# A two-layer macaron block on one core: the edges of the expert loops re-ordered (early gathers, transposes, result loads and routing steps)

## The chip, the core and the metric

The kernel runs as one program on one core of a Trainium2 chip. A core has five engines that run their own instruction streams and meet at semaphores: TensorE (PE; its weight loads are PEld), VectorE (DVE), ScalarE (ACT), GpSimd (POOL) and SyncE (SP, which here only starts transfers). The metric is the device time of one execution in microseconds.

## The reference

```python
x = x + 0.5 * ffn(layernorm(x))          # first layer, "f0"
x = x + attn(layernorm(x))               # "a": per batch row of 512 tokens, one head of 128
x = x + 0.5 * ffn(layernorm(x))          # second layer, "f1", the same weights
# ffn, 2048 tokens of 512, 16 experts of inner size 128 in 4 groups:
scores = softmax(xt @ router_w + router_b) + router_bias
keep   = the 2 groups with the largest member;  idx = the 2 best experts in them
y = sum over the 2 chosen of score * ((silu(xt@w1+b1) * (xt@w2+b2)) @ w3 + b3)
z = (silu(xt@sw1+sb1) * (xt@sw2+sb2)) @ sw3 + sb3          # shared expert, inner size 256
# attn: softmax(q k^T / sqrt(128)) v @ Wo + bo,  q, k, v = x Wqkv + bqkv
```

## The kernel before, in words

The 2048 tokens are 16 tiles of 128, in four groups g of four. Every engine's program is written out by hand in one order, and all waits are explicit semaphores. Products of float32 data use a high and a low float16 half each ("high parts" by ACT, "low parts" by DVE, three products).

**First layer.** SP loads x by group. DVE takes the statistics of a group (L992), POOL the inverse root (L351), DVE normalizes (L1017); PE transposes each tile (`fill_T`, L650), ACT copies it out of PSUM (L471) and stores the normalized row to memory for the gathers, DVE makes the low part (L974), and PE does the router's small products (L663, L668). `shared_part` runs the shared expert on a group: four gate-up products m = 0..3 (12 matmuls of 512 columns each, L641), then down products for the tiles i (L724 to L731). For the second half f = 1 of the inner size these need ACT's and POOL's work on the last gate-up: a copy (L500), a product (L358), a high part (L486) and a low part (L360). POOL adds each tile to x (L369). ACT and DVE also split the expert weights, 48 pieces of 512 columns (L589 and L983): `PIECES` says after which step ACT takes how many, and DVE takes the last twelve behind the router's index work.

**Routing.** DVE chooses experts for all 16 tiles at once (`route_choose`; ACT's exponential `router_exp`, L564, is in its middle), counts them with PE's help (`prefix`, L748 to L752), makes one-hot matrices (L1184 to L1188), which PE turns into a table of rows (`table`, L762), and `route_index` makes gather and scatter rows from it (L1200, L1201). Tokens of one expert fill blocks of 128 rows; a program always has 47 blocks, and places and blocks that no token fills have an index out of range.

**Experts.** For each block b: POOL gathers 128 rows (L376), PE transposes them (`block_T`, L856), ACT copies (L575), DVE makes the low part (L1229), PE does the gate-up (L872 to L879), ACT a silu (L569), DVE the product (L1217), PE a transpose (L886), DVE two copies (L1222, L1224), PE the down product (L894, L641), DVE copies it out (L1238) and POOL scatters it to a result in memory, `y_d` (L382). `AHEAD` is 3: block b + 2 is transposed while block b is multiplied. The first two transposes stand ahead of the loop, behind the last shared part. The last shared group of the second layer runs behind its expert loop.

**Combine and attention.** SP loads the two results of each tile (`load_results`, L313, 512 KB a tile, into buffers `yin` that other stages have left); ahead of the first it waits until all 47 blocks of each of four ring places are scattered (L307, L308). DVE adds them with the gates (`combine`, L964, L966). In the first layer each group is then normalized and attention runs over the four groups, with the second layer's normalizing between; behind it come the shared parts, router and experts of the second layer, in group order 1, 3, 2, experts, 0, and a last combine whose tiles ACT's queue stores (L625).

## Time and profile before

| | us |
|---|---|
| median of 3 runs (lowest, highest) | 670.03 (669.6, 670.28) |
| the profiled execution, its own time | 667.51 |
| its span, first to last instruction | 665.6 |
| PE busy | 553.4 (83%) |
| DVE busy | 479.8 (72%) |
| POOL busy | 322.7 (48%) |
| ACT busy | 229.7 (35%) |
| granted TensorE clock, mean | 0.943 |

The span is what the trace shows; the 1.9 us up to the execution's own time lie outside the first and last instruction. The median of the runs is 2.5 us above the profiled execution. Shares of busy time are means over stages with different limits, so the change is read stage by stage. By stage the span is: to 146 us first layer up to its expert loop; to 281 its loop; to 430 combine and attention; to 492 the second layer's shared parts and routing; to 626 its expert loop; then the last combine.

### The profile page before, as it was taken

The numbers are of one execution on the slowest core, as the hardware profiler recorded it, in microseconds if no ns is written. First come the engines' busy times: TensorE is split into PE (matmuls) and PEld (weight loads), VectorE is DVE, ScalarE is ACT, GpSimd is POOL, SyncE is SP. The second block draws the span as 40 slices with busy tenths as digits, with TensorE's granted clock in tenths as the row PEclk, the third lists the DMA queues.
The fourth block names the chain that finished last, engine by engine and source line by source line (L and its number), as shares of the span: only waits on it lengthen the run. The fifth ranks groups of instructions, "written<-read, shape, count | busy, mean of one in ns | idle before, by whom it ended". The sixth has DMA issues, their size and how long they took to land.

```text
span 665.6 us, 11142 instructions
## 1 busy us (share of the span) xinstructions
PE 553.4 (83%) x3716; PEld 368.1 (55%) x3716; DVE 479.8 (72%) x1013; ACT 229.7 (35%) x457; POOL 322.7 (48%) x296
## 2 busy tenths in 40 slices
PE   1586787849999999809779999989979999999970
PEld 1243333327777777505538576544457777777520
DVE  3889899767777777659887653739927777777498
ACT  1335665253333233103515252443332333332120
POOL 0364354566777776402240303035487777776360
PEclk9988997969999999958998999999989999999985
DMA  9875700144454521083300000110036355420099
GB/s 326 308 288 203 299 1 1 46 113 154 147 170 145 179 97 33 2 315 96 95 32 33 33 33 4 61 65 0 1 94 192 135 176 158 153 96 17 17 389 352
DMA packets 35554, 84.15 MB, mean 126 GB/s; under 512 B 8618, under 2 KB 8746, under 8 KB 34352
## 3 DMA queue, kind: packets, MB, share of 16 engines
q0 software_dynamic: 15040, 33.60, 15.9%
q1 hardware_dynamic: 13408, 37.13, 15.4%
q10 hardware_dynamic: 7056, 12.74, 5.0%
q8 instruction: 34, 0.56, 0.4%
q14 instruction: 16, 0.13, 0.1%
HBM read 61.92 MB, written 37.22 MB: 149 GB/s over the span
## 4 chain that ended last, share of the span: by engine, by line
PE 58%; DVE 26%; issue 6%; ACT 3%; DMA 3%; POOL 3%; ACTq 0%; DVEq 0%; POOLq 0%; SPq 0%
PE bank L641 13%; PE bank L875 6%; PE bank L876 6%; PE bank L879 6%; PE bank L856 6%; DVE x L966 4%; DVE w L983 4%; DVE x L964 4%; PE bank L894 3%; DVE st L992 3%; PE bank L775 2%; PE bank L817 2%; PE bank L809 2%; PE bank L782 2%; PE bank L650 2%
## 5 line engine op out<-in xcount | busy, mean ns | idle before, releaser
L382 POOL DMA_INDIRECT y_d<-xT,sidx x94 | 95.1, 1012 | 59.2 <-DVE xT L1238 54.5
L376 POOL DMA_INDIRECT work<-xn_d,gidx x94 | 97.6, 1038 | 32.1 <-issue 26.3
L875 PE MATMUL bank<-w,xT 128*128 x376 | 88.8, 276 | 0.0
L876 PE MATMUL bank<-w,xT 128*128 x376 | 88.7, 276 | 0.0
L569 ACT ACTIVATE xT<-bank 128x128 f32<-128x128 f32 x94 | 26.1, 278 | 169.8 <-PE bank L879 169.8
L351 POOL TENSOR_TENSOR rstd<-veps,mhalf 128x4 f32<-128x4 f32 x12 | 13.4, 1120 | 145.7 <-DVE veps L1001 145.7
L641 PE MATMUL bank<-xT,sw 128*128 128x512 f16 x336 | 79.0, 393 | 4.4 <-ACT shared L494 2.2
L1217 DVE TENSOR_TENSOR xT<-xT,bank 128x128 f32<-128x128 f32 x94 | 27.1, 288 | 76.1 <-ACT xT L569 76.1
L641 PE MATMUL bank<-w,work 128*128 x282 | 76.2, 379 | 0.0
L1229 DVE TENSOR_TENSOR xT<-bank,xT 128x512 f16<-128x512 f32 x94 | 63.9, 681 | 10.4 <-ACT xT L575 10.4
L1238 DVE COPY xT<-bank 128x512 f32<-128x512 f32 x94 | 64.0, 681 | 0.9 <-PE bank L641 0.9
L575 ACT ACTIVATE xT<-bank 128x512 f16<-128x512 f32 x94 | 56.0, 597 | 16.0 <-PE bank L856 16.0
L856 PE MATMUL bank<-keep,work 128*128 128x128 f32 x376 | 57.5, 276 | 4.1 <-DMA work<-xn_d,gidx 3.9
L641 PEld LDWEIGHTS bank<-xT,sw 128*128 128x128 f16 x336 | 32.9, 100 | 44.7 <-issue 7.2
L879 PE MATMUL bank<-w,xT 128*128 x376 | 57.2, 275 | 0.0
L650 PE MATMUL bank<-keep,xn 128*128 128x128 f32 x144 | 24.4, 308 | 34.0 <-DVE xn L1017 33.9
L369 POOL TENSOR_TENSOR x<-x,work 128x512 f32<-128x512 f32 x32 | 42.8, 1349 | 19.0 <-ACT work L518 18.6
L983 DVE SCALAR_TENSOR_TENSOR w<-w 128x512 f16<-128x512 f32 x46 | 42.2, 933 | 8.7 <-ACT w L589 8.3
L856 PEld LDWEIGHTS bank<-keep,work 128*128 128x128 f32 x376 | 44.4, 142 | 6.6 <-DMA work<-xn_d,gidx 4.4
L650 PEld LDWEIGHTS bank<-keep,xn 128*128 128x128 f32 x144 | 19.6, 158 | 46.3 <-DVE xn L1017 25.4
L875 PEld LDWEIGHTS bank<-w,xT 128*128 128x128 f16 x376 | 37.2, 99 | 14.1
L471 ACT ACTIVATE xT<-bank 128x512 f16<-128x512 f32 (+1 forms) x44 | 25.7, 596 | 51.0 <-PE bank L650 49.7
(183 smaller groups left out, 1106.8 us busy)
## 6 DMA issues: line engine op xcount, KB each, us to landing
xT<-y_d SPq DMA_DIRECT2D x16, 512.0 KB, 6.6
w<-w_in SPq DMA_DIRECT2D x7, 1024.0 KB, 6.8
xn_d<-xn ACTq DMA_DIRECT2D x20, 256.0 KB, 2.0
work<-y_d SPq DMA_DIRECT2D x10, 512.0 KB, 7.1
x<-x_in SPq DMA_DIRECT2D x4, 1024.0 KB, 12.7
out<-x ACTq DMA_DIRECT2D x16, 256.0 KB, 5.4
w<-w_in SPq DMA_DIRECT2D x1, 3584.0 KB, 11.7
xn_d<-work ACTq DMA_DIRECT2D x12, 256.0 KB, 2.3
```

Of the source, the lines that this page charges most:

```text
L376: pool.indirect_dma_start(xg[:, s, :], None, xn_d[l][:, :], bass.IndirectOffsetOnAxis(ap=gidx[:, b:b + 1], axis=0), bounds_check=last_toke ...
L382: pool.indirect_dma_start(y_d[l][:, :], bass.IndirectOffsetOnAxis(ap=sidx[:, b:b + 1], axis=0), yo[:, s, :], None, bounds_check=last_resul ...
L575: nc.scalar.activation(xgT[:, b % AHEAD, :, 0, :], bank[b % 2][:, :].rearrange("p (c n) -> p c n", c=KC), ACT.Copy).then_inc(gTc_s, 1)
L641: ins = pe.matmul(o, lhs(l_part), rhs(r_part), start=start and l_part + r_part == 0, stop=stop and l_part == 1)
L650: ins = pe.transpose(bank[k % 2][:, c * P:(c + 1) * P], xn_slots[XN_AT[LN_AT[kind, g, i]]][:, c * P:(c + 1) * P], ident)
L856: ins = pe.transpose(bank[s][:, c * P:(c + 1) * P], xg[:, r, c * P:(c + 1) * P], ident)
L875: pe.matmul(o, xgT[:, r, c, 0, :], weights(c, 0), start=False, stop=False)
L876: pe.matmul(o, xgT[:, r, c, 0, :], weights(c, 1), start=False, stop=False)
L879: ins = pe.matmul(o, xgT[:, r, c, 1, :], weights(c, 0), start=False, stop=(c == KC - 1))
L983: ve.scalar_tensor_tensor(out=low, in0=w, scalar=WS, in1=high, op0=ALU.mult, op1=ALU.subtract).then_inc(wlo_s, 1)
L1229: ve.tensor_tensor(xgT[:, r, :, 1, :], bank[b % 2][:, :].rearrange("p (c n) -> p c n", c=KC), xgT[:, r, :, 0, :], ALU.subtract).then_inc(g ...
L1238: ve.tensor_copy(yo[:, r, :], bank[6 + b % 2][:, :]).then_inc(yo_s, 1)
```

## The change

It has nine parts.

1. x of group 0 is loaded as four transfers with a semaphore each, and its statistics wait tile by tile.
2. Weight pieces: `PIECES` of group 3 takes eight (the first two ahead of the copies of the down products), two more stand behind the first block's silu; DVE's last twelve low parts are spread around the first blocks, and PE waits for the last only ahead of the first down product.
3. `block_T` of blocks 0 and 1 stands among the last shared down products, with ACT's copies of them; POOL gathers block 0 right behind the low part of f = 0, and blocks 1 to 3 one place earlier.
4. `route_index` also counts the blocks that hold tokens (four more DVE instructions). SP loads those counts and waits, ahead of the first results, only for the scatters of these; it loads five tiles of the first layer and three of the second so, and then waits for all 47. In the first layer the buffers are in another order, and ACT waits for all scatters ahead of its first attention copy.
5. The variance of the first attention group is done for three tiles and then for one, with two inverse roots; its tiles use four other buffers.
6. The value bias: 16 matmuls of 128 columns in attention are taken out; one 512-column float32 product of bias and `wo` behind the expert loop and one DVE addition to `bo` take their place.
7. Second layer, first shared part: the four last rows and their router products stand inside the first two gate-ups; `router_exp` stands behind the second activation.
8. Second layer: `prefix` and `table` stand behind the second gate-up of their shared part (before: behind the last one, and behind the third).
9. The output is stored by SP's queue, between the loads of the last nine buffers, where ACT's queue stored it.

```diff
-        PIECES = [..., [0, 0, 0, 0, 3, 3, 2, 2]]
+        PIECES = [..., [0, 0, 0, 2, 2, 2, 2, 0]]
+        AFTER_BLOCK = 2
...
+        LAST = [10, 11, 13, 2, 6, 7, 8, 9, 12]
+        YIN_AT = [0, 1, 3, 4, 5, 6, 7, 0] + [1, 6, 7, 0] * 2 + [LAST[n % len(LAST)] for n in range(NT)]
+        BESIDE_BLOCKS = [5, 3]
...
                 if m == 0:
+                    sp.wait_ge(lim_s, l + 1)
+                    used = [sp.value_load(lim[0:1, l * RING + s:l * RING + s + 1], min_val=ring_base(l, s) + 16 * (FULL // RING),
+                                          max_val=ring_base(l + 1, s)) for s in range(RING)]
+                    for s in range(RING):
+                        sp.wait_ge(put_s[s], used[s])
+                    sp.wait_ge(zadd_s, NT * l + GT * BEFORE[l])
+                if m == BESIDE_BLOCKS[l]:
                     for s in range(RING):
                         sp.wait_ge(put_s[s], ring_base(l + 1, s))
...
+            for i in range(GT):
+                sp.dma_start(x[:, i, :], xv[:, i, :]).then_inc(x0_s[i], 16)
...
+            for m, t in enumerate(TILES[1]):
+                sp.wait_ge(comb_s, NT + m + 1)
+                sp.dma_start(out[t * P:(t + 1) * P, :], x[:, t, :]).then_inc(out_s, 16)
+                if m + len(LAST) < NT:
+                    load_results(1, m + len(LAST))
...
+                    if early and f == 0:
+                        rows_ready(l)
+                        gather(l, 0)
...
+                    if u == G and m == 1:
+                        router_exp(l)
...
+            WITHIN_BEHIND = [2, 1]
+                    if within and m == WITHIN_BEHIND[l]:
                         within(l)
...
+                    if u == l * G + BEFORE[l] - 1 and f == SF - 1 and i >= GT - 2:
+                        pe.wait_ge(index_s, l + 1)
+                        block_T(l, i - (GT - 2))
...
-                    ins = pe.matmul(bank[5][:, i * P:(i + 1) * P], sel_bv[:, :], b12[:, 0:HD], start=False, stop=True)
...
-                pe.wait_ge(index_s, l + 1)
-                for b in range(AHEAD - 1):
-                    block_T(l, b)
                 if l == 0:
-                    pe.wait_ge(wlo_s, SMALL + NP)
+                    pe.wait_ge(wlo_s, SMALL + KC * E * 2 * FI // PIECE)
...
+            pe.wait_ge(attw_s, 32)
+            pe.matmul(bank[2][:, :], keep[:, C_BQKV + 2:C_BQKV + 3].to_broadcast([P, P]), wo, start=True, stop=True).then_inc(bv_s, 1)
...
-            low_parts(SMALL + CUTS[3], NP - CUTS[3])
             experts(0)
+            ve.wait_ge(bv_s, 1)
+            ve.tensor_tensor(bo[:, :], bank[2][:, :], bo[:, :], ALU.add).then_inc(bva_s, 1)
```

Where DVE passes from routing to the first layer's expert loop (`eoh` is the last routing result, `w` the weight pieces, `xT<-bank` the low part of a gathered block), before:

```order
L1211 CAST eid<-work 1x48
L1212 TENSOR_SCALAR eoh<-work,keep 128x48
L983 SCALAR_TENSOR_TENSOR w<-w 128x512 x10
L983 SCALAR_TENSOR_TENSOR w<-xn,w 128x512 x2
L1229 TENSOR_TENSOR xT<-bank,xT 128x4x128 x2
L1217 TENSOR_TENSOR xT<-xT,bank 128x128
```

and now:

```order
L1259 TENSOR_SCALAR eoh<-work,keep 128x48
L1262 TENSOR_SCALAR work<-keep,s 128x48
L1263 TENSOR_REDUCE work<-work 128x4
L1265 TENSOR_SCALAR lim<-work 1x3
L1266 TENSOR_SCALAR lim<-work 1x1
L1028 SCALAR_TENSOR_TENSOR w<-w 128x512 x6
L1284 TENSOR_TENSOR xT<-bank,xT 128x4x128
L1028 SCALAR_TENSOR_TENSOR w<-w 128x512 x2
L1284 TENSOR_TENSOR xT<-bank,xT 128x4x128
L1272 TENSOR_TENSOR xT<-xT,bank 128x128
L1028 SCALAR_TENSOR_TENSOR w<-w 128x512 x2
L1284 TENSOR_TENSOR xT<-bank,xT 128x4x128
```

Four counting instructions are new, six of the twelve low parts of weights stand ahead of the first block's low part, and the other six between the first blocks.

PE at the first shared part of the second layer (12 matmuls of L641 or L667 are one gate-up, L650 or L676 a transposed tile, L663 and L668 or L689 and L694 its router products), before:

```order
L641 MATMUL bank<-xT,sw 128x512 x12
L650 MATMUL bank<-keep,xn 128x128 x4
L641 MATMUL bank<-xT,sw 128x512 x12
L650 MATMUL bank<-keep,xn 128x128 x4
L663 MATMUL bank<-rw,work 128x32 x3
L668 MATMUL bank<-rw,work 128x16 x4
L663 MATMUL bank<-rw,work 128x32
L650 MATMUL bank<-keep,work 128x128 x4
```

and now:

```order
L667 MATMUL bank<-xT,sw 128x512 x12
L676 MATMUL bank<-keep,xn 128x128 x8
L667 MATMUL bank<-xT,sw 128x512 x6
L676 MATMUL bank<-keep,work 128x128 x4
L689 MATMUL bank<-rw,work 128x32 x3
L694 MATMUL bank<-rw,work 128x16 x4
L689 MATMUL bank<-rw,work 128x32
L667 MATMUL bank<-xT,sw 128x512 x3
```

Two tiles are transposed behind the first gate-up, and the other two and all router products stand within the second, where they were spread over all four.

## Rows read from the trace of the kernel before

**Rows 1.** The page's chain of work that ended last, by engine.

```profile
PE 58%; DVE 26%; issue 6%; ACT 3%; DMA 3%; POOL 3%; ACTq 0%; DVEq 0%; POOLq 0%; SPq 0%
```

**Rows 2.** Waits of the whole run: engine, line waited for, total us, times, longest.

```profile
DVE st L992 <- DMA x<-x_in: 6.8, 1, 6.8
```

**Rows 3.** Timeline of DVE at the start; issues of transfers: count, size, landing us.

```profile
6.79 2.47 DVE L992 BATCH_NORM_STATS2 st<-x 128x6 f32<-128x512 f32 x4 [6.79 <-DMA x<-x_in]
...
xn_d<-xn ACTq DMA_DIRECT2D x20, 256.0 KB, 2.0
```

**Rows 4.** Timeline, 129 to 154 us, PE, DVE, ACT and POOL.

```profile
145.82 0.37 PE L872 MATMUL bank<-b,eoh 128*128 128x256 bf16 x1 [6.80 <-issue]
...
153.56 0.38 PE L894 MATMUL bank<-b,eoh 128*128 128x512 bf16 x1
...
136.76 2.75 DVE L983 SCALAR_TENSOR_TENSOR w<-w 128x512 f16<-128x512 f32 x3 [0.31 <-ACT w L589]
...
136.11 1.14 ACT L589 ACTIVATE w<-w 128x512 f16<-128x512 f32 x2
...
142.35 1.07 ACT L575 ACTIVATE xT<-bank 128x512 f16<-128x512 f32 x2
...
131.93 1.26 POOL L376 DMA_INDIRECT work<-xn_d,gidx  x1 [0.19 <-issue]
```

**Rows 5.** Timeline, 279 to 314 us, PE and then DVE.

```profile
279.75 0.81 PE L641 MATMUL bank<-w,work 128*128 x3
...
311.68 1.98 PE L792 MATMUL bank<-work 128*128 128x512 f32 x4 [0.78 <-ACT work L526]
...
280.60 0.69 DVE L1238 COPY xT<-bank 128x512 f32<-128x512 f32 x1 [0.21 <-PE bank L641]
288.02 0.75 DVE L964 SCALAR_TENSOR_TENSOR x<-shared,gates,x 128x512 f32<-128x512 f32 x1 [6.72 <-DMA shared<-y_d]
...
298.63 1.00 DVE L1017 TENSOR_SCALAR xn<-x,mv,rstd 128x512 f32<-128x512 f32 x2 [1.23 <-POOL rstd L351]
...
301.70 0.75 DVE L964 SCALAR_TENSOR_TENSOR x<-xT,gates,x 128x512 f32<-128x512 f32 x1
```

**Rows 6.** Stretches: length, five engines' busy us (instructions), clock, DMA share, GB/s.

```profile
257.00:260.00 3.00, 3.00 (x26) 2.36 (x24) 2.19 (x6) 0.88 (x2) 2.21 (x3) 1.00 0.03 0
...
602.00:605.00 3.00, 3.00 (x25) 2.34 (x24) 2.19 (x6) 0.88 (x2) 2.21 (x3) 1.00 0.03 0
```

**Rows 7.** Timeline of PE in attention's first group, value products.

```profile
314.39 0.22 PE L784 MATMUL bank<-b,sel_bv 128*128 128x128 bf16 x1
314.45 1.11 PE L782 MATMUL bank<-work,xT 128*128 128x128 f32 x8
```

**Rows 8.** Timeline, 447 to 484 us, DVE and then PE.

```profile
447.19 0.42 DVE L1113 TENSOR_REDUCE s<-bank 128x16 f32<-128x256 f32 x1 [2.40 <-ACT bank L564]
...
477.66 0.57 PE L762 MATMUL bank<-work 128*128 128x48 f16 x16 [0.65 <-DVE work L1188]
...
483.64 0.39 PE L724 MATMUL bank<-sw,shared 128*128 128x512 f16 x1 [0.87 <-ACT shared L486]
```

**Rows 9.** Timeline of PE at the second layer's first blocks.

```profile
491.10 1.07 PE L856 MATMUL bank<-keep,work 128*128 128x128 f32 x4 [1.94 <-DMA work<-xn_d,gidx]
492.16 0.37 PE L872 MATMUL bank<-b,eoh 128*128 128x256 bf16 x1
...
495.19 0.27 PE L872 MATMUL bank<-b,eoh 128*128 128x256 bf16 x1
```

**Rows 10.** Timeline of DVE in the last combine; one stretch of all engines.

```profile
626.39 0.69 DVE L1238 COPY xT<-bank 128x512 f32<-128x512 f32 x1 [0.21 <-PE bank L641]
633.60 0.75 DVE L964 SCALAR_TENSOR_TENSOR x<-work,gates,x 128x512 f32<-128x512 f32 x1 [6.52 <-DMA work<-y_d]
...
658.00 0.75 DVE L966 SCALAR_TENSOR_TENSOR x<-xT,gates,x 128x512 f32<-128x512 f32 x1
...
650.00:660.00 10.00, 0.00 (x0) 0.00 (x0) 9.75 (x15) 0.00 (x0) 0.00 (x0) 0.58 1.05 406
```

More of the change, by code:

```diff
@@ L354, in shared_part @@
                 u = SH(l, g)
+                early = u == l * G + BEFORE[l] - 1
                 for f in range(SF):
@@ L611, in _ @@
             experts(0)
+            for s in range(RING):
+                act.wait_ge(put_s[s], ring_base(1, s))
             for i in range(GT):
@@ L672, in _, with block_T @@
             waiting = []
+            def block_T(l, b):
+                r, s = b % RING, b % 2
+                pe.wait_ge(got_s[r], 16 * (ring_uses(l, b) + 1))
+                if b >= 2:
+                    pe.wait_ge(glo_s, l * NB + b - 1)
+                for c in range(KC):
+                    ins = pe.transpose(bank[s][:, c * P:(c + 1) * P], xg[:, r, c * P:(c + 1) * P], ident)
+                ins.then_inc(gT_s, 1)
             def fill(kind, g, i):
@@ L702, in shared_part @@
                                       c == 0, c == KC - 1)
-                    ins.then_inc(gu_s, 1)
-                    if within and m == TABLE_BEHIND:
+                        if c == KC - 1:
+                            ins.then_inc(gu_s, 1)
+                        if last:
+                            last_rows(m, c)
+                    if within and m == WITHIN_BEHIND[l]:
                         within(l)
-                    for tile in beside[m] if beside else share(beside_gate_up, m):
+                    for tile in share(beside_gate_up, m):
                         fill(*tile)
@@ L915, in experts @@
                         block_h_T(l, b - 1)
+                    if l == 0 and b == 2:
+                        pe.wait_ge(wlo_s, SMALL + NP)
                     if b >= 2:
@@ L1240, in experts @@
             def experts(l):
-                for b in range(AHEAD - 1):
-                    block_low(l, b)
+                rest = SMALL + CUTS[3]
+                if l == 0:
+                    low_parts(rest, 6)
+                block_low(l, 0)
+                if l == 0:
+                    low_parts(rest + 6, 2)
+                block_low(l, 1)
                 for b in range(NB + 2):
@@ L1247, in experts @@
                         block_hT(l, b - 1)
+                    if l == 0 and b < 2:
+                        low_parts(rest + 8 + 2 * b, 2)
                     if b + AHEAD - 1 < NB:
```

135 lines of the change are left out of this document (77 added, 58 removed).

## The prediction

> **What bounds the kernel now.** I read the chain of work that ended last first. It is 58% PE and 26% DVE [rows 1], so no engine alone sets the time, and each stage has to be asked for its own last wait. I then read the list of waits and the timeline at each stage's edge.
>
> At the start everything waits for the first megabyte of x; it is the only wait for an input load in the whole list [rows 2], so what is won there moves the whole first layer. In the first expert loop PE has no gap, but ahead of it PE sits 6.80 us until the last low part of the weights is made, and runs its first products at half the clock. Behind the loop DVE sits 6.72 us: the last copy ends at 281.3, and the scatter of it, its landing and the load of the results follow one another before the first addition at 288.02 [rows 5]. DVE then works nearly without a pause to the first attention group. At the second layer's experts PE waits 1.94 us for the second gathered block and again runs at half the clock: gate-up and transpose take 3.03 us from 492.16 to 495.19 [rows 9]. At the end there is the same hole as behind the first loop, 6.52 us, and then DVE adds tile after tile [rows 10].
>
> The sum below is made against the profiled execution's own 667.5 us (span 665.6 and 1.9 around it); the median of the runs, 670.0, is 2.5 above it.
>
> **Part 1, x in four pieces: 1.8 us.** The four statistics take 2.47 us behind the landing [rows 3]. With pieces that land in turn only the last one's, a quarter or 0.6, stays behind the last landing, which moves little, since the bytes are the same. That is 1.85 gained; the three more issues on SP delay loads that nothing waits for. Lower bound: if pieces were served strictly one behind another at the 2.0 us of a 256 KB store [rows 3], the fourth would land 8.0 us after the first issue, where the statistics begin now at 6.79, and the part would gain nothing (-0.1). Upper bound: all of the 2.47. I take 1.8, since the 256 KB transfers of this kernel are issued while others are under way.
>
> The Trainium skill, "DMA: Bandwidth & Descriptors", section Bandwidth, speaks against this part: it wants transfers of 1 MiB or more, and its fit gives each 2.0 us plus the bytes at 436 GB/s. Served one after another by that fit, the four would take 10.4 us and the part would cost about 2.6 us; as an estimate from that page the forecast would be 653. No row before shows four such loads in a row.
>
> **Parts 2 and 3, first expert loop: 4.9 us.** The first gate-up, at 145.82, needs all low parts; now it needs only block 0's low part and the gate-up weights, which are split by then. I walked the new orders with these rows: a low part 0.92 us (three in 2.75), a high part 0.57 (two in 1.14), an ACT copy of a block 0.54 to 0.6, a gather 1.26 [rows 4]. The four counting instructions push DVE by about 1 us. ACT has the first block copied at about 137.3, behind six high parts and three shared copies; PE's first gate-up starts there, 8.4 us earlier. But ACT and DVE still have six pieces to split and take turns with them: the second gate-up waits for ACT's copy to 141.7, the third to 145.7, and the first down product, which now waits for the last piece, starts at 148.7 where it stood at 153.56 [rows 4]. From there PE is the bound again. So 4.9 stays of 8.4: the wait turns into three short ones and one for the pieces. Bounds: 2 if each piece takes DVE 0.4 more beside POOL's adds (twelve of them), 6.8 if none of the ACT turns is on the path.
>
> **Parts 4 to 6, behind the first loop: 8.1 us and 0.7.** That the last blocks are empty is in the traffic: from 257 on the first loop moves nothing, 24 us before its end, and from 602 on the second [rows 6]. Five tiles of 512 KB at the 400 GB/s or so of the last combine [rows 10] take 7 us and lie inside those 24. So DVE can add at once, but first comes part 6: PE's last product ends at 280.4 (three matmuls from 279.75), the new float32 product takes 0.9 (two take 1.98 to their end), DVE's addition to `bo` 0.7. First addition at 282.25 instead of 288.02: 5.75. Waiting for the split of the variance is free: from the first addition to the first normalized tile DVE has now 10.6 us, of which 1.23 is waiting for POOL [rows 5]; with three tiles' inverse root made while the fourth is added, this goes, and one more short variance instruction comes: 1.05. The four normalizations, 3.07 us to 301.70 [rows 5] because two wait for a buffer, take 4 x 0.46 with four buffers: 1.2. Together 8.0 to 8.1; all of it on DVE, which is the bound here until attention's first group. Results 5 to 7 wait for all scatters as before and land about 6 us ahead of their use. Bounds: 6.5 if POOL's last scatters slow DVE's additions, 9 if part 6 hides. The 12 bias matmuls in the groups 1 to 3, where PE bounds, cost 0.06 each, the distance to the next start [rows 7]: 0.7.
>
> **Parts 7, 8 and 3, second layer to its loop: 1.5 us.** In the walk the last logits come 5.1 us earlier, and the exponential no longer waits 2.40 us [rows 8] behind ACT's high part, so that routing runs 7.0 us ahead. `prefix`, now behind the second gate-up of the next part, takes 1.5 of that back, since PE gets there later than DVE. The rest, 5.5, is not worth 5.5: PE was already late. Its table products wait only 0.65 us [rows 8] for DVE. What moves on PE: the 0.65 goes, 1.1 us of waits for the low parts go, the 1.94 for the gathered block goes [rows 9]. Against that `prefix` covered the second half's activations of its shared part; without it PE waits there as it does in the other parts, 0.87 [rows 8] and some 0.6, 1.5 in all; and the gather of block 0 stands ahead of POOL's product that the last down products need, 0.4. PE then reaches the first gate-up at 491.7, 0.5 ahead; with no idle before it, it runs at the full clock, and the second gate-up starts at 493.7 instead of 495.19. Bounds: -0.5 if the clock falls all the same, 2.5 if the new stalls hide.
>
> **Parts 4 and 9, the last combine: 4.3 us.** Three tiles are there when DVE's last copy ends at 627.1, and are added by 631.4. The others wait for all 47 scatters as now, so the fourth tile is ready at 633.60, when now the first is. DVE ends at the place where its 13th tile ends now, 658.75 instead of 663.1 [rows 10]. The transfers have a say: 13 loads of 512 KB and 16 stores of 256 KB are 11.0 MB, 27 us at 406 GB/s [rows 10], from 631 to 658. It is nearly the same time, so bounds are 2.5 and 5.4. The queue of SP carries all of it now; a store waits for its addition, and the loads behind that store wait too, but nine buffers are under way by then.
>
> **Sum.** 1.8 + 4.9 + 8.1 + 0.7 + 1.5 + 4.3 = 21.3. The profiled execution would take 646.2, and the median of runs 648.7.
>
> **The rivals.** First, the loops' starts give nothing, as the weight pieces inside the first loop hold DVE for as long as they stood ahead of it, and the second start loses its clock. For it: ACT and DVE have the same pieces to make. Against it: 8.4 us of free time open at the first gate-up. Gain 14.9, 655.1.
>
> Second, the change does not load early: the counts name blocks up to the last, and SP still waits for all 47. Against it: the loops' last 24 us move nothing [rows 6]. Gain 21.3 - 5.75 - 4.3, 658.8.
>
> Third, the last combine is bound by one queue with loads and stores in turn. For it: the DMA share is 1.05 already [rows 10]. The tail's term goes, 653.0.
>
> Fourth, the pieces of x are served one behind another: part 1 gives nothing, 650.5 by the row's 2.0 us.
>
> Fifth, on the other side: PE, with gaps at both loop starts, keeps the half clock inside the loops. A gate-up with its transpose takes 3.03 us at the low level [rows 9] against 1.4 and 0.44 at the full one, with the other products some 2.6 us a block. It decides from 8 blocks of 94 on, and would give over 670. Against it: PE has no gap in the loops, and the clock of their stretches is 1.00 [rows 6].
>
> **How the numbers follow.** The forecast has 0.68, the first rival 0.14, the second 0.04, the third 0.07, the fourth 0.04, the fifth 0.03. All bounds at their worst at once are a gain of 10.7 (-0.1 + 2 + 6.5 + 0.3 - 0.5 + 2.5, where the 0.3 takes the bias matmuls for half hidden), all at their best 27.0 (2.4 + 6.8 + 9 + 0.9 + 2.5 + 5.4). As so many terms hardly all fall short together, I take gains of 13.5 to 27.5 as the range, 642.5 to 656.5, which holds the first, third and fourth rival too. 0.2%, 1.3 us, is about what a measurement here tells from no change. Faster by more 0.95, within 0.02, slower 0.03.
>
> **What the profile after would show.** Statistics of the first tile before 5.5 us and the last before 7.6. The first gate-up some 10 us earlier than now, with two waits of PE for ACT's copies before the third. The first addition within 1.5 us of the last block's copy, and no wait of DVE for POOL's inverse root. PE's first gate-up of the second loop without the wait for a gather, at the full clock. In the last combine three tiles and then a gap of about 2 us. The forecast is wrong if DVE's additions behind the loops take much over 0.75 us, if PE's clock is low for long at a loop's start, or if the later result loads make DVE wait.

## The result, and the profile after

| | before | after |
|---|---|---|
| median of 4 runs (lowest, highest), us | 669.82 (666.78, 670.28) | 651.14 (649.9, 651.98) |
| profiled execution, its span | 667.51, 665.6 | 649.9, 647.9 |
| PE, DVE, POOL busy | 553.4, 479.8, 322.7 | 550.0, 478.4, 325.5 |

The ratio is 0.9729, with a 95% interval of 0.9695 to 0.9763. The forecast was 648.7 in a range of 642.5 to 656.5. The profiles differ by 17.7, the forecast sum was 21.3. The sum is checked by places that both traces have, each with what it has gained so far:

| place | before | after | gained | step | forecast |
|---|---|---|---|---|---|
| statistics of the first four tiles aggregated | 9.30 | 6.88 | 2.42 | part 1: 2.42 | 1.8 |
| last copy of the first expert loop | 280.60 | 276.11 | 4.49 | parts 2, 3: 2.07 | 4.9 |
| PE, a tile behind the first group's scores | 325.15 | 312.61 | 12.54 | parts 4 to 6: 8.05 | 8.1 |
| first gate-up of the second layer's shared parts | 427.42 | 413.58 | 13.84 | bias matmuls: 1.30 | 0.7 |
| last copy of the second expert loop | 626.39 | 611.99 | 14.40 | parts 7, 8, 3: 0.56 | 1.5 |
| last addition | 662.35 | 644.69 | 17.66 | parts 4, 9: 3.26 | 4.3 |

Each step is the difference of two single executions, and two of the steps have to be read with that in mind. The first is that of parts 2 and 3. From the statistics to the last shared gate-up ahead of the first loop both kernels run the same program, and yet of the 2.42 only 0.86 is left there (the kernel before, then the changed one):

```profile
124.30 2.75 PE L641 MATMUL bank<-xT,sw 128*128 128x512 f16 x12
```

```profile
123.44 2.75 PE L667 MATMUL bank<-xT,sw 128*128 128x512 f16 x12
```

Counted from this place, parts 2 and 3 gave 3.63 and not 2.07. In the other eleven traces with the four loads the same lead is anything from -0.07 to 2.64; the stretches of half clock lie at other places in each (from 60 to 64 the clock was 0.57 here and 1.00 before, from 52 to 60 it was 1.00 here and 0.79 before), but what takes the lead was not followed further. The second is the step of parts 7, 8 and 3. Seven more traces run the same program from the second layer's shared parts to the end of its loop; beside the kernel before they gain 0.18 at best and lose 2.38 at worst. The 0.56 is the best of eight, and the middle of them is a loss of 0.2.

The first line of the chain of work that ended last has three points less for DVE than in [rows 1]:

```profile
PE 58%; DVE 23%; issue 7%; ACT 4%; POOL 4%; DMA 2%; another core or an unknown queue 1%; ACTq 0%; SPq 0%; DVEq 0%; POOLq 0%
```

At the start the changed kernel's DVE reads the first tile at 3.68 and goes through the others with one stop of 0.30, where it stood until 6.79 [rows 3]:

```profile
3.68 0.69 DVE L1037 BATCH_NORM_STATS2 st<-x 128x6 f32<-128x512 f32 x1 [3.68 <-DMA x<-x_in]
4.67 2.17 DVE L1037 BATCH_NORM_STATS2 st<-x 128x6 f32<-128x512 f32 x3 [0.30 <-DMA x<-x_in]
6.88 0.38 DVE L1044 BATCH_NORM_AGGREGATE mv<-st 128x2 f32<-128x6 f32 x4
```

Ahead of the first loop PE waits for ACT's high part and POOL's low part (1.79 and 0.63) and then runs at the lower level of its clock, as the stretch in front shows (columns as in [rows 6], the clock is 0.51). The timelines of PE, ACT, DVE and POOL follow, to the loop's start:

```profile
132.00:135.40 3.40, 3.40 (x11) 1.74 (x10) 2.99 (x5) 3.05 (x6) 2.93 (x3) 0.51 0.90 331
```

```profile
131.16 0.39 PE L780 MATMUL bank<-sw,shared 128*128 128x512 f16 x1 [0.63 <-POOL shared L383]
138.15 0.27 PE L917 MATMUL bank<-b,eoh 128*128 128x256 bf16 x1 [0.58 <-ACT xT L504]
142.98 0.39 PE L917 MATMUL bank<-b,eoh 128*128 128x256 bf16 x1 [2.67 <-ACT xT L504]
149.94 0.27 PE L917 MATMUL bank<-b,eoh 128*128 128x256 bf16 x1
...
140.72 1.23 ACT L618 ACTIVATE w<-w 128x512 f16<-128x512 f32 x2 [3.03 <-DVE w L1028]
142.33 0.59 ACT L504 ACTIVATE xT<-bank 128x512 f16<-128x512 f32 x1
...
137.72 0.69 DVE L1284 TENSOR_TENSOR xT<-bank,xT 128x512 f16<-128x512 f32 x1 [1.67 <-ACT xT L504]
138.32 2.96 DVE L1028 SCALAR_TENSOR_TENSOR w<-w 128x512 f16<-128x512 f32 x2
...
138.84 1.29 POOL L392 TENSOR_TENSOR x<-x,work 128x512 f32<-128x512 f32 x1
```

The first gate-up is 7.67 earlier than in [rows 4], but the second waits 2.67 for ACT's copy, which stands behind two weight pieces, which wait 3.03 for DVE, whose two low parts take 2.96 beside POOL's addition (the first 2.36, the second 0.68). From the fourth gate-up on, 149.94, the loop is 4.49 ahead and stays so to its end.

Behind the first loop the hole of 6.72 [rows 5] is gone. DVE goes from the last copy to the addition to `bo` and to the results, and normalizes four tiles without a wait, from 287.32 on. From the first addition to the first normalized tile it takes 9.67 instead of 10.61, and for the four tiles 1.83 instead of 3.07:

```profile
276.11 0.69 DVE L1293 COPY xT<-bank 128x512 f32<-128x512 f32 x1 [0.21 <-PE bank L667]
277.04 0.69 DVE L1386 TENSOR_TENSOR bo<-bank,bo 128x512 f32<-128x512 f32 x1 [0.24 <-PE bank L973]
277.65 0.74 DVE L1009 SCALAR_TENSOR_TENSOR x<-shared,gates,x 128x512 f32<-128x512 f32 x1
...
287.32 1.00 DVE L1064 TENSOR_SCALAR xn<-x,mv,rstd 128x512 f32<-128x512 f32 x2
...
289.15 0.74 DVE L1009 SCALAR_TENSOR_TENSOR x<-xT,gates,x 128x512 f32<-128x512 f32 x1
```

For attention, the kernel before and then the changed one. The first rows are the places of the table; the value products of a later group begin at 409.12 and 395.67, and the next products of PE stand 3.95 and 3.57 behind that:

```profile
325.15 0.66 PE L650 MATMUL bank<-keep,xn 128*128 128x128 f32 x4 [2.51 <-DVE xn L1017]
...
409.12 1.05 PE L782 MATMUL bank<-work,xT 128*128 128x128 f32 x8
...
427.42 2.75 PE L641 MATMUL bank<-xT,sw 128*128 128x512 f16 x12
```

```profile
312.61 0.66 PE L676 MATMUL bank<-keep,xn 128*128 128x128 f32 x4 [1.05 <-DVE xn L1064]
...
395.67 3.73 PE L838 MATMUL bank<-work,xT 128*128 128x128 f32 x32
399.24 0.60 PE L854 MATMUL bank<-keep,work 128*128 128x128 f32 x4
...
413.58 2.75 PE L667 MATMUL bank<-xT,sw 128*128 128x512 f16 x12
```

In the second layer, PE of the changed kernel and two rows of its POOL:

```profile
451.45 0.39 PE L777 MATMUL bank<-sw,shared 128*128 128x512 f16 x1 [0.84 <-ACT shared L519]
...
470.88 0.39 PE L777 MATMUL bank<-sw,shared 128*128 128x512 f16 x1 [1.24 <-ACT shared L519]
...
476.74 0.27 PE L917 MATMUL bank<-b,eoh 128*128 128x256 bf16 x1
...
478.74 0.27 PE L917 MATMUL bank<-b,eoh 128*128 128x256 bf16 x1
...
480.83 0.66 PE L707 MATMUL bank<-keep,work 128*128 128x128 f32 x4 [0.51 <-DMA work<-xn_d,gidx]
...
484.35 0.66 PE L707 MATMUL bank<-keep,work 128*128 128x128 f32 x4 [1.34 <-DMA work<-xn_d,gidx]
...
485.82 0.27 PE L917 MATMUL bank<-b,eoh 128*128 128x256 bf16 x1
...
478.38 2.50 POOL L392 TENSOR_TENSOR x<-x,work 128x512 f32<-128x512 f32 x2
481.05 1.02 POOL L399 DMA_INDIRECT work<-xn_d,gidx  x1 [0.16 <-issue]
```

The second gate-up is 16.45 ahead of the one at 495.19 [rows 9]. The fourth is only 14.39 ahead of the kernel before, where it stands at 500.21: the wait for a gather has moved from the second block to the fourth and fifth, as POOL now issues the fifth gather behind its last two additions. That lead of 14.4 holds to the loop's end.

In the last combine three tiles are added at once, and then DVE waits 3.11 for the fourth, whose load SP issues 4.01 behind the beginning of the last copy (3.56 for the first load before):

```profile
611.99 0.69 DVE L1293 COPY xT<-bank 128x512 f32<-128x512 f32 x1 [0.21 <-PE bank L667]
612.60 0.74 DVE L1009 SCALAR_TENSOR_TENSOR x<-work,gates,x 128x512 f32<-128x512 f32 x1
...
620.14 0.75 DVE L1009 SCALAR_TENSOR_TENSOR x<-work,gates,x 128x512 f32<-128x512 f32 x1 [3.11 <-DMA work<-y_d]
...
644.69 0.75 DVE L1011 SCALAR_TENSOR_TENSOR x<-xT,gates,x 128x512 f32<-128x512 f32 x1
```

### The profile page after: what moved, and what is told of

It reads as the page before. It is cut to its first block, busy times and chain, and to the rows that moved or that the text cites. A ratio compares the mean times of both kernels' runs of the same rounds, so it can differ in the third digit from the quotient of the medians.

```text
span 647.9 us, 11124 instructions
## 1 busy us (share of the span) xinstructions
PE 550.0 (85%) x3664; PEld 365.6 (56%) x3702; DVE 478.4 (74%) x1022; ACT 229.7 (35%) x457; POOL 325.5 (50%) x297
## 4 chain that ended last, share of the span: by engine, by line
PE 58%; DVE 23%; issue 7%; ACT 4%; POOL 4%; DMA 2%; another core or an unknown queue 1%; ACTq 0%; SPq 0%; DVEq 0%; POOLq 0%
PE bank L667 15%; PE bank L920 6%; PE bank L921 6%; PE bank L924 6%; PE bank L707 6%; DVE x L1011 4%; DVE x L1009 4%; DVE st L1037 3%; DVE w L1028 2%; PE bank L831 2%; PE bank L939 2%; PE bank L864 2%; PE bank L872 2%; PE bank L931 2%; PE bank L917 2%
## 5 line engine op out<-in xcount | busy, mean ns | idle before, releaser
L399 POOL DMA_INDIRECT work<-xn_d,gidx x94 | 99.6, 1059 | 27.6 <-issue 26.5
L667 PE MATMUL bank<-xT,sw 128*128 128x512 f16 x336 | 79.3, 393 | 4.4 <-ACT shared L527 2.2
L667 PE MATMUL bank<-w,work 128*128 x282 | 76.2, 379 | 1.6
L667 PEld LDWEIGHTS bank<-xT,sw 128*128 128x128 f16 x336 | 32.8, 100 | 44.4 <-issue 6.8
L1028 DVE SCALAR_TENSOR_TENSOR w<-w 128x512 f16<-128x512 f32 x46 | 40.2, 893 | 5.5 <-ACT w L618 5.2
L676 PE MATMUL bank<-keep,xn 128*128 128x128 f32 x136 | 22.6, 303 | 23.2 <-DVE xn L1064 23.0
L667 PEld LDWEIGHTS bank<-w,work 128*128 128x128 f16 x282 | 27.6, 98 | 23.0
```

The costliest lines, as they stand in the source:

```text
L399: pool.indirect_dma_start(xg[:, s, :], None, xn_d[l][:, :], bass.IndirectOffsetOnAxis(ap=gidx[:, b:b + 1], axis=0), bounds_check=last_toke ...
L667: ins = pe.matmul(o, lhs(l_part), rhs(r_part), start=start and l_part + r_part == 0, stop=stop and l_part == 1)
L1028: ve.scalar_tensor_tensor(out=low, in0=w, scalar=WS, in1=high, op0=ALU.mult, op1=ALU.subtract).then_inc(wlo_s, 1)
```

## The experiments

Each is the changed kernel with one edit, unless it says otherwise. A stretch inside a trace separates more than a total does. I use four: first to fourth gate-up of the first loop (11.79 in the changed kernel), the same in the second (9.08), from the first gate-up of the second layer's shared parts to the first of its loop (63.16), and from the last block's copy to the last addition (32.70). The changed kernel itself was run again beside the later ones.

> The changed kernel itself once more, beside the next two on the same chip, as what they are to be compared with. Expected: 649.9 to 652 as before; the stretch from the first to the fourth gate-up 11.6 to 12.2 in the first loop (11.79) and 9.0 to 10.1 in the second (9.08 in the first profile, up to 10.06 in others with the same code and a clock of 1.00 there).

Measured: 651.07 (650.14 to 653.0), ratio 0.9739 (0.9719 to 0.9759). The stretches are 12.17, 11.32, 63.40 and 32.69. The second was expected at no more than 10.1. Here the fifth block's gather, at the same place behind POOL's additions, costs PE more than in the first profile, and the clock from 480 to 490 is 0.83:

```profile
485.83 0.97 PE L707 MATMUL bank<-keep,work 128*128 128x128 f32 x4 [2.43 <-DMA work<-xn_d,gidx]
...
488.52 0.42 PE L917 MATMUL bank<-b,eoh 128*128 128x256 bf16 x1
```

**x in one transfer.** 

```diff
-            for i in range(GT):
-                sp.dma_start(x[:, i, :], xv[:, i, :]).then_inc(x0_s[i], 16)
+            sp.dma_start(x[:, 0:GT, :], xv[:, 0:GT, :]).then_inc(x0_s[0], 16)
...
-                    ve.wait_ge(x_s[g] if g else x0_s[i], 16)
+                    ve.wait_ge(x_s[g] if g else x0_s[0], 16)
```

> The changed kernel with x of group 0 as one transfer of 1 MB again (part 1 undone). My theory: the statistics start about 3.1 later, at 6.8 as before, are aggregated at 9.3 instead of 6.88, and all of it moves the first layer: the first gate-up of the first expert loop at 140.6 instead of 138.15, total 1.8 to 2.4 longer. First rival: later waits (the other groups of x, the weight pieces) take the early start back; then the gate-up stays within 0.5 of 138.15 and the total within 0.5. Second rival, the estimate by the rule on large transfers: the one large transfer makes the total about 2.6 shorter.

Measured: 652.87 (652.14 to 654.44), ratio 0.9761 (0.9727 to 0.9796). The statistics are aggregated at 9.20, the first gate-up is at 139.97, 1.82 later, and the median is 1.7 to 1.8 above the changed kernel's two. The intervals of the ratios overlap, but start and first loop both say what my theory says: the first loop's last copy is at 278.35, later than in any of the twelve traces with the four loads (277.47 at the latest). Four small transfers beat the large one here.

**The fifth gather ahead of POOL's last addition.**

```diff
-                    if early and i + 1 < RING:
-                        gather(l, i + 1)
+                    if early:
+                        if i + 1 == RING:
+                            pool.wait_ge(gT_s, l * NB + 1)
+                        gather(l, i + 1)
...
-                    if b + RING < NB:
+                    if b and b + RING < NB:
```

> The changed kernel with the gather of the fifth block ahead of POOL's last addition of the shared part, not behind it. My theory: the second loop gives back 2.06 of what its start had won (16.45 ahead of before at the second gate-up, 14.39 from the fourth on), as the fourth and fifth block are gathered too late; PE's wait of 1.34 ahead of the fifth transpose goes or falls under 0.3, the fourth gate-up is at 484.6 instead of 485.82, and the total is 1.0 to 1.3 shorter; the first loop does not move (within 0.3). Rival: the wait for a gather only covers the turns of ACT and DVE at the loop's start; then the fourth gate-up moves by less than 0.3, and so does the total.

Measured: 649.87 (649.74 to 650.1), ratio 0.9721 (0.9687 to 0.9755). PE's wait is gone:

```profile
484.24 0.66 PE L709 MATMUL bank<-keep,work 128*128 128x128 f32 x4
...
485.70 0.27 PE L919 MATMUL bank<-b,eoh 128*128 128x256 bf16 x1
```

First to fourth gate-up of the second loop takes 6.90, where ten traces with the gather behind the addition have 9.08 to 11.32. The fourth gate-up is at 485.70 and not at 484.6, because this execution lost 1.9 ahead of the loop: the stretch up to it is 65.06, with a clock of 0.93 from 470 to 495 where the changed kernel had 1.00. PE being late covers a part of the wait too. What the edit itself moved is read on POOL: it issues the fifth gather 7.61 behind that of the second block, where it was 8.84, and these 1.23 are most of the 1.34 that PE had waited. So the mechanism is shown, and how much of the wait would be left at the full clock is not; the total alone would show neither. The later two kernels with this edit (below) lost to the clock at the same place, the ten traces without it did not. Here the fall begins at 473.3, ahead of the moved gather's 480.27, so the edit does not explain it directly; a link is not excluded.

**Prefix and table behind the last gate-ups.**

```diff
-            shared_part(1, 3, within=prefix)
-            shared_part(1, 2, within=table)
+            shared_part(1, 3, between=prefix)
+            shared_part(1, 2, between=table)
```

> The changed kernel with prefix and table of the second layer each behind the last gate-up of their shared part, not behind the second. My theory: in the changed kernel PE waits 0.84 and 0.63 for the second half's activations behind the gate-ups of the second shared part and 1.24 and 0.63 in the third, since nothing stands there any more; with prefix and table there the waits fall to under 0.7 in each part, the second part's down products end 1.7 earlier, and the first gate-up of the second loop is 1.5 to 2.7 earlier than 476.74. Rival: the table is now about 3.5 later in its order, and POOL's gather of block 0, which waits for it, stands ahead of POOL's product that the last down products need; then the second part still ends 1.7 earlier, the third waits longer, and the first gate-up stays within 0.5 of 476.74.

Measured: 651.7, ratio 0.9748 (0.9714 to 0.9782), stretch to the loop 63.33. The rival held: POOL waits for the row numbers ahead of the gather, and with it for the product behind it, so that PE's wait of 1.24 becomes 2.56:

```profile
468.71 1.12 POOL L399 DMA_INDIRECT work<-xn_d,gidx  x1 [2.28 <-DVE gidx L1247]
```

**Part 8 undone.**

```diff
-            WITHIN_BEHIND = [2, 1]
+            WITHIN_BEHIND = [2, 2]
...
-            shared_part(1, 3, within=prefix)
+            shared_part(1, 3, between=prefix)
```

> The changed kernel with part 8 undone: prefix behind the last gate-up of the second shared part, table behind the third of the next, as before the change. My theory: prefix behind the last gate-up covers the activations that PE waits for now (0.84 and 0.63 of the second part), which ends 1.7 earlier, and DVE's matrices, 14 behind the prefix, are ready for the table behind the third gate-up, so that the gather of block 0 is not late: the first gate-up of the second loop is 1.5 to 2.2 earlier, measured from the first gate-up of the second layer's shared parts (63.16 in the changed kernel, 61 to 61.7 here), unless the clock falls there; total 1 to 2 shorter. Rival: the earlier prefix and table are what lets the gather of block 0 and the routing be in time; then the first gate-up is at 63.2 or later by the same measure, and the total the same or longer.

Measured: 649.83, ratio 0.9719 (0.9698 to 0.9741), stretch to the loop 62.29, against 63.11 to 63.80 in eight traces with prefix and table as changed and no fall of the clock there. By this one trace part 8 costs about 0.8 to 1.5 and does not help (the intervals of the ratios overlap), but undoing it gave less than I expected: POOL's gather of block 0 took 1.90 and PE still waited behind it:

```profile
466.79 1.90 POOL L399 DMA_INDIRECT work<-xn_d,gidx  x1 [0.59 <-DVE gidx L1247]
...
470.71 0.39 PE L777 MATMUL bank<-sw,shared 128*128 128x512 f16 x1 [1.65 <-ACT shared L519]
```

**ACT's pieces behind its copy of the second block.**

```diff
-        PIECES = [..., [0, 0, 0, 2, 2, 2, 2, 0]]
+        PIECES = [..., [0, 0, 0, 2, 2, 2, 0, 2]]
```

> The changed kernel with ACT's two weight pieces that stand ahead of its copy of the second gathered block put behind that copy. My theory: the second gate-up of the first loop waits 2.67 because ACT's copy stands behind two pieces, which wait 3.03 for DVE; with the copy ahead of them the second gate-up starts at 139.7 to 140.5 instead of 142.98, the fourth at 147 to 148 instead of 149.94, and the total is 2 to 3 shorter. Rival: the pieces themselves are the bound, since DVE and ACT take turns over them and DVE's take 1.48 each beside POOL's additions where they take 0.66 else; then the second gate-up is early but the first down product, which waits for the last piece, stays within 0.5 of 149.3, the fourth gate-up too, and the total as well.

Measured: 652.86, ratio 0.9768 (0.9732 to 0.9805). My theory fell. The second gate-up is early, and the fourth is later than ever, 13.64 behind the first:

```profile
139.65 0.27 PE L917 MATMUL bank<-b,eoh 128*128 128x256 bf16 x1
...
151.30 0.27 PE L917 MATMUL bank<-b,eoh 128*128 128x256 bf16 x1
...
138.25 4.17 DVE L1028 SCALAR_TENSOR_TENSOR w<-w 128x512 f16<-128x512 f32 x2
```

The first of these two low parts takes 3.58, until POOL is through with two additions in a row. The rival had the fourth gate-up at its old place; it came 1.4 later. What starts the loop is the round of the weight pieces between ACT and DVE, not the copy that happens to be queued in it.

**Two low parts ahead of the first block's.**

```diff
-                    low_parts(rest, 6)
+                    low_parts(rest, 8)
                 block_low(l, 0)
-                    low_parts(rest + 6, 2)
+                    low_parts(rest + 8, 2)
...
-                    if l == 0 and b < 2:
-                        low_parts(rest + 8 + 2 * b, 2)
+                    if l == 0 and b == 0:
+                        low_parts(rest + 10, 2)
```

> The changed kernel with two of DVE's low parts of weights ahead of the low part of the first gathered block, and each later pair one place earlier. My theory, after the pieces were only put later on ACT and the loop began no earlier: the last piece sets the first loop's start, and the pieces go round between ACT and DVE in pairs, as a high part may only be two pieces ahead of the last low part. DVE has the next pair's high parts at 136.7 but waits until 137.72 for the block and makes them only from 138.32 on. With the pair ahead of the block the round is 2 to 4 earlier: second gate-up at 140 to 141.5 instead of 142.98, first down product at 145 to 146.5 instead of 149.1, fourth gate-up at 145.5 to 147.5 instead of 149.94, total 2.5 to 4 shorter. Rival: DVE's parts beside POOL's additions take 1.48 each, wherever they stand, so that the last piece moves by less than 1, and the low part of the first block is late for its gate-up as well: fourth gate-up 149.0 to 150.9, total within 1.

Measured: 648.46 (647.66 to 651.49), ratio 0.9716 (0.9683 to 0.9749). First to fourth gate-up takes 10.30, 1.5 less than 11.79; nine traces with the old order have 11.57 to 12.20. The fourth gate-up, 147.09, is 2.85 earlier, but half of that is the first gate-up at 136.79, behind a stretch with the full clock, and the intervals of the ratios overlap. So the order of the pieces is a cause, and the rival has its share too, since DVE's pairs are long where POOL adds:

```profile
133.00 4.85 DVE L1028 SCALAR_TENSOR_TENSOR w<-w 128x512 f16<-128x512 f32 x4 [0.70 <-ACT w L618]
...
138.37 3.45 DVE L1028 SCALAR_TENSOR_TENSOR w<-w 128x512 f16<-128x512 f32 x2
...
138.17 2.49 POOL L392 TENSOR_TENSOR x<-x,work 128x512 f32<-128x512 f32 x2
```

**No early loads in the second layer, and then in the first.** In each, the numbers read from `lim` are replaced by the full ones for one layer:

```diff
-                    used = [sp.value_load(...) for s in range(RING)]
+                    if l == 1:
+                        used = [ring_base(l + 1, s) for s in range(RING)]
+                    else:
+                        used = [sp.value_load(...) for s in range(RING)]
```

> The changed kernel without the early loads in the second layer: all its results wait for all 47 scatters. My theory: DVE idles 7.2 to 8.2 behind the last block's copy and then adds 16 tiles instead of 13, so its last addition is 51.5 to 52.5 behind the copy begins minus 15, that is 36.5 to 37 (before 35.96, changed kernel 32.70); total 3.8 to 4.4 longer. Rival: the tail is bound by SP's queue, on which a load stands behind a store and the store behind its addition; then the early tiles are worth less than 2.5.

Measured: 654.44 (651.88 to 655.23), ratio 0.9778 (0.9748 to 0.9808); of the expected numbers 36.5 to 37 is the distance meant. It is 36.49, so the early loads are worth 3.79 at the end; the rival falls.

> The changed kernel without the early loads in the first layer: all results wait for all 47 scatters. My theory, the size of the term in the forecast: the first addition comes 7.2 to 8 behind the beginning of the last block's copy instead of 1.54, and as DVE is the bound until the second attention group, all of that, 5.7 to 6.5, is in the total. Rival: PE and ACT, which attention needs too, take a part of it up, so that the total is less than 4 longer.

Measured: 657.23 (654.97 to 658.15), ratio 0.9828 (0.9798 to 0.9858). The first addition comes 7.36 behind the last copy's beginning instead of 1.54, and the median is 6.2 above the changed kernel's 651.07: all of it is in the total.

**The output on ACT's queue again.** 

```diff
-                sp.wait_ge(comb_s, NT + m + 1)
-                sp.dma_start(out[t * P:(t + 1) * P, :], x[:, t, :]).then_inc(out_s, 16)
+                act.wait_ge(comb_s, NT + m + 1)
+                act.dma_start(out[t * P:(t + 1) * P, :], x[:, t, :]).then_inc(out_s, 16)
```

> The changed kernel with part 9 undone: the output is stored by ACT's queue, behind its last copies, and SP only loads. My theory: 11.0 MB have to be moved either way, and DVE's additions have no wait, so DVE's last addition stays within 0.5 of 32.7 behind the beginning of the last block's copy; the stores, which can only start when ACT is through at about 20 behind that copy, are then late by less than 1 at the end: total 0 to 1 longer. Rival: one queue with loads and stores in turn holds the tail back, and without it the total is 0.5 to 2 shorter. Second rival: the stores, all issued late, end the kernel: 9 to 10.5 for 4.2 MB from about 632 on would still end by 645, so this needs their beginning later than 635.

Measured: 650.54 (650.12 to 651.47), ratio 0.9736 (0.9713 to 0.9759), last addition 32.68 behind the copy. Part 9 does nothing either way.

**Four things together.** The fifth gather, the low parts and part 8 undone as above, and one more edit:

```diff
                     pool.tensor_tensor(sh_h[:, f, :], sh_h[:, f, :], sh_u, ALU.mult).then_inc(shmul_s, 1)
+                    if l and early and f == 1:
+                        rows_ready(l)
+                        gather(l, 0)
...
-                    if early and f == 0:
+                    if not l and early and f == 0:
```

> The changed kernel with four things together: two low parts ahead of the first block's (as tried alone), the fifth gather of a layer ahead of POOL's last addition (as tried alone), prefix and table of the second layer back at their old places (as tried alone), and, new, POOL's gather of the second layer's block 0 behind the product of f = 1 and not ahead of it, where it took 1.90 and the last down products waited 1.65 and 0.63. My theory: the four act at different places and add up: first to fourth gate-up of the first loop 10.3 instead of 11.8; first gate-up of the second loop 61 to 61.8 behind the first of the shared parts instead of 63.2; first to fourth gate-up there 6.9 to 7.3 instead of 9.1 to 10; together 5 to 6.5, total 644.5 to 646.5. Rival: what is won at the second loop's start is lost again, since PE reaches the blocks before their gathers land; then the fourth gate-up of the second loop is less than 2 earlier by the same measure (72.2 to 73.7 in the changed kernel), and the total is over 647.5.

Measured: 644.83 (644.42 to 645.37), ratio 0.9646 (0.9628 to 0.9665), 6.2 below the changed kernel beside it, whose interval of ratios lies clear of this one. First to fourth gate-up takes 9.35 and 6.65. The stretch to the second loop is 64.06, not 61 to 61.8: PE waited 0.85 and 1.20 at the last down products and then ran at a clock of 0.80 and 0.78 from 466 to 474. The trace of the next kernel has the same (0.84 and 1.21, then 0.84 and 0.73, stretch 63.67). So the second loop's start gave less than the sum that my theory made, and what the new edit is worth, which was not tried alone, is not shown.

**POOL's last two additions of the first layer out of the way**, in the kernel with the four things:

```diff
+                    if not (early and l == 0 and i >= 2):
+                        add_shared(u, t, i)
...
+                    if l == 0 and b == 3:
+                        for i in (2, 3):
+                            add_shared(G - 1, (G - 1) * GT + i, i)
```

> The kernel with the four things together, and POOL's additions of the first layer's last two tiles to x, which nothing in the loop waits for, put behind its gather of the eighth block. My theory: DVE's low parts of weights (0.68 each alone) are held up while POOL adds; in the kernel with the four things the pairs at the loop's start take 2.23 and 2.04 beside one addition each. Without the additions both pairs take 1.3 to 1.4, the first to fourth gate-up of the first loop 7.8 to 8.6 instead of 9.35, and the total is 0.7 to 1.5 shorter than 644.83. Rival: it is POOL's gathers (1.28 each), not its additions, that stand beside DVE's parts; then the pairs stay over 1.9, and stretch and total within 0.4.

Measured: 645.57 (643.62 to 647.03), ratio 0.9659 (0.9633 to 0.9685). The pairs take 1.28 each:

```profile
139.45 1.28 DVE L1040 SCALAR_TENSOR_TENSOR w<-w 128x512 f16<-128x512 f32 x2
...
141.45 1.28 DVE L1040 SCALAR_TENSOR_TENSOR w<-xn,w 128x512 f16<-128x512 f32 x2
...
129.94 3.44 DVE L1040 SCALAR_TENSOR_TENSOR w<-w 128x512 f16<-128x512 f32 x4
```

and the first loop's stretch 8.13 instead of 9.35, so the additions were what held them up, and the rival, POOL's gathers, falls. The total is not shorter. In the trace the last shared gate-up, ahead of everything that was changed, came 2.3 later (124.25 instead of 121.98), and with it the first gate-up, by 1.1. Between the two a low part of POOL took 2.36 beside four of DVE's (at 129.94), where it took 1.15 in the kernel with the four things.

## Why the prediction was right, and where it was not

The total lies 2.4 above the forecast and inside its range. Part 1 and parts 4 to 6 hold, parts 2 and 3, the bias matmuls and the last combine were mis-sized, and in the second layer a wait that was to go only moved, so that its term came to about nothing. There is some luck in the total: the bias term came out 0.6 above its forecast, and the profiled execution has the best of eight traces in the second layer. Point by point:

**Part 1** was worth 2.42 at its place and 1.8 in the median of its own experiment, against 1.8; in the profiled execution itself 0.86 of it was left at the last shared gate-up. The pieces are not served one after another at 2.0 each: the first statistics start at 3.68, and the last end at 6.84. The Trainium skill ("DMA: Bandwidth & Descriptors", section "Anatomy of one DMA — SWDGE (gpsimd) path") has the fit that the prediction used, for transfers that GpSimd issues; these are issued by SP. The estimate from it, pieces served one after another, was a loss of 2.6. No trace agrees with that condition, and with one large transfer the kernel is slower.

**Parts 2 and 3** gave 2.07 in the table where 4.9 was forecast, and 3.63 counted from the last shared gate-up, 3.6 to 4.4 in nine traces: a mis-sized term inside its bounds of 2 and 6.8. The step that failed is "ACT has the first block copied at about 137.3 ... PE's first gate-up starts there". That is 13.0 behind the last shared gate-up of the kernel before (124.30); measured it is 14.71 (138.15 behind 123.44). There PE waited 1.79 and 0.63 for the last down products and then ran at half the clock from 132.0 to 135.4. In after_again it waited 0.90 and 1.83, the clock was 1.00, and the distance 13.60, so the start with the half clock costs some 1.1 more, and 0.6 is left without it. From the first gate-up on the walk held: it gave back 3.5 of 8.4 up to the first down product, and the trace gives back 3.2 of 7.67 up to the fourth gate-up.

Its price for a low part, 0.92, was wrong both ways: the pair at 138.32 took 2.96, the next two pairs 1.28 each. In all fourteen traces each of DVE's last twelve low parts that takes longer than 0.7 ends 0.55 or 0.56 behind the end of an operation of POOL (140.68 behind 140.13 in the changed kernel, 141.22 behind 140.66 in low_ahead, with two additions in a row). As ACT may be only two pieces ahead, the delay went round once more through ACT's 3.03. The Trainium skill ("SBUF — State Buffer", section "SBUF: two separate sides") says that a VectorE operation with two inputs in SBUF and a GpSimd operation that reads SBUF take a common pair of ports by turns, and that whichever starts first has it for its whole length while the other stands. The traces agree that the two do not share: the same pair takes 2.23 beside the addition and 1.28 with the addition moved away. They do not agree on the turn, as far as the profile dates the starts: the low part that stands began at 138.32, the addition at 138.84.

**Parts 4 to 6** gave 8.05 against 8.1. The early loads carry 5.82 of it (1.54 instead of 7.36 behind the copy), against 5.75. The rest is read from the rows and was not tried alone: 0.94 for the split variance against 1.05, 1.24 for the four buffers against 1.2. The bias matmuls gave 1.30 against 0.7, a mis-sized term: by the distance to the next start each costs 0.06, but PE's four value products of a group end 0.38 earlier without their four, 0.095 each. For the twelve that is 1.14; the other 0.16 was not traced, and part 6 was not tried alone.

**Parts 7, 8 and 3** gave 0.56 at the loop's end where 1.5 was forecast, and about nothing in the middle of eight traces. "The 1.94 for the gathered block goes" failed: the wait went to the fourth and fifth block, 0.51 and 1.34 in the first profile and up to 2.43 at the fifth block in others, because moving three gathers one place earlier left none between POOL's last two additions. The first and second gate-up were 1.58 and 2.61 ahead of what attention had won, more than forecast. Part 8 by itself costs 0.8 to 1.5 by its one trace, near what the forecast had for the stalls behind it (1.5).

**Parts 4 and 9, the last combine** gave 3.26 against 4.3. Early loads give 3.79, and part 9 nothing. Most of the missing 1.04 is the fourth tile: it is ready 8.15 behind the last copy's beginning and not 7.21 as before, and 7.35 to 8.49 in the other traces with early loads. Half of these 0.94 pass before SP issues its load (4.01 instead of 3.56 behind the copy), half between issue and addition (4.14 instead of 3.65). Why they differ stays open.

Of the rivals, the first fell in the first loop: 3.2 of the 7.67 won at the first gate-up were given back by the fourth, but the forecast itself had 3.5 of 8.4. In the second loop it was nearer the truth than the forecast, as the start's gain was mostly lost, to the wait for a gather and, in some traces, to the clock behind it. The second and third fell (first_late and last_late take away what the loads gave; the output's queue doesn't matter). The fourth fell. The fifth did not come: in the first loop, from 140 to 280, the clock was 0.98 to 1.00 in every trace of a changed kernel.

## What to carry to other kernels

Work that is moved in among other work has to be looked at two places further on: moving the first gathers earlier emptied the place behind them, and the wait came back two and three blocks later. Splitting work over two engines that take turns is bounded by the slower turn, and an addition on a third engine that nobody waits for can double that turn. Where a total moves by less than its runs scatter, a stretch between two fixed instructions, compared over several traces, tells more. And a step read from one pair of traces can be off by as much as it measures: the same program had a lead of -0.07 to 2.64 at one place.

## What the runs showed of the hardware

The same gather, at the same place in the program, made PE wait 1.34 to 2.43 in ten executions. What sets that time was not tried. In front of the second loop waits of PE of the same length, 1.24 or 1.25 and then 0.63 at the last down products, were followed by the full clock in eight traces and by half of it in one, which cost some 1.9. In front of the first loop waits of 1.79 or 1.80 and then 0.63 were followed by a stretch of half the clock in eight traces, and waits of 0.90 and 1.83 by the full clock in five. A low part takes 0.68 on DVE alone and up to 3.58 beside POOL's additions. In front of the first loop of the changed kernels POOL's own low part took 1.15 or 1.16 where DVE's low parts began behind it, and 2.35 or 2.36 where they began 0.06 or 0.07 behind its beginning.
